# Two cross-attentions on eight cores: weight chunks loaded ahead of x, a second set of PSUM banks for the second weight product, and a new order of calls on every engine

## The chip, the cores and the metric

One Trainium2 chip, all eight cores, each with its own two of the sixteen batches and its own copy of the weights. The cores don't exchange data. The time is that of the slowest core, in device microseconds (us). Engines: PE is TensorE, DVE is VectorE, ACT is ScalarE, POOL is GpSimd, SP is SyncE, which here only issues DMAs.

## The reference, cut to what matters

x is (16, 256, 512), the two contexts are (16, 256, 256), all weights and values are float32.

```python
def _cma(x1, x2, ...):                      # once for context a, once for context v
    x1n, x2n = _ln(x1, ln1_g, ln1_b), _ln(x2, ln2_g, ln2_b)
    q, k, v = x1n @ Wq + bq, x2n @ Wk + bk, x2n @ Wv + bv
    attn = softmax(einsum('bqe,bke->bqk', q, k) * e ** -0.5)
    return einsum('bqk,bke->bqe', attn, v) @ Wo + bo
output = out_a + out_v + text               # text is x
residual = output
return _ln(output, ln_g, ln_b) @ fc_W + fc_b + residual
```

## The kernel before, in words

Each core holds its two batches as four row tiles of 128 (`TILES`), two per batch. m is 0 or 1 for the two contexts, b for the two batches; a scores index k from 0 to 3 is (m, b).

The weights are joined on the chip. qk0 and qk1 hold, in four chunks of 128 rows each (385 KB a chunk), the transposed Wk, bk, bq and the transposed Wq side by side. `joined_weights(m, e)` adds chunk e's part of Wq times Wk into four PSUM banks (`M_banks[m]`): four matmuls with 258 columns, each of which runs as two instructions. After the fourth chunk ACT's `hi_M` writes each bank scaled as a rounded copy M_hi, DVE's `lo_M` writes what the rounding left as M_lo, and ACT's `query_product` reads the bank once more for a bias term; a bank is free after that. ACT's `bias_product` does the like with the qk chunks themselves. POOL's `sum_bias_products` and `sum_products` add these products up, three adds of 514 columns and one of 257 for each m, and TensorE's `key_term(m)` reduces the sum over the partitions.

x is normalised by DVE and POOL: `x_moments(b)` (two statistics, two aggregations), POOL's `rstd_x(b)`, DVE's `norm_x(b)`. TensorE's `turn_z1(b)` transposes it in eight instructions, four column blocks k with two row tiles each, into `z1T_banks`; ACT's `hi_z1` and DVE's `lo_z1` write it as high and low parts. `project_batch(k, b)` multiplies M of m = 0 with one batch, twelve matmuls of 256 columns in three passes (high with high, high with low, low with high); `project(k)` does M of m = 1 with both batches at once, 512 columns. `ctx_moments`, `rstd_ctx`, `norm_ctx`, `turn_z2` and `evict_z2` do for the contexts what is done for x. `scores`, `row_max`, `exp_biases`, `exp`, `invert`, `normalise`, `turn_probs`, `evict_probs` are the softmax and its transposition. `output_weights(i)` joins Wv and Wo in the same way from the vo loads, with `hi_WA`, `lo_WA` and a bias row (`output_row`, `shift_row`) behind it, `context` and `output` apply it, and `residual`, `y_moments`, `centre_y`, `turn_y`, `hi_y`, `lo_y`, `linear`, `result` and `store` are the last layer, by row tile. `constant_row(0)` and `constant_row(1)` spread the two bias rows over the partitions; TensorE's `turn_y(2)` waits for the second one's eviction (`rows_ready`), as the bank is the same. `hi_fc`, `lo_fc` and `linear_row` prepare the last matrix from the 1 MB load of `load_fc`.

Nothing plans at run time. Each engine has one list of calls, written out by hand at the end of its block, and runs it in that order; semaphores hold a call until what it needs is there. A call that waits holds everything behind it in the list of its engine. All loads are issued by SP in the order of its list onto one hardware queue, which 16 DMA engines serve.

Eight PSUM banks exist, four named `prod`, four named `turn`. Before the change both joined products use the four `prod` banks one after the other, so the second one's first matmuls wait for the evictions of the first:

```python
M_banks = (prod, prod)
z1T_banks = turn
...
if m == 1 and e == 0:
    pe.wait_ge(query_products, j + 1)
```

The lists of before are the removed and kept lines of the diff below. TensorE starts with `warm_up`, eleven matmuls on a tile of ones, each of two instructions.

## Time and profile before

| what | value |
|---|---|
| time before, median of 3 runs | 100.23 us (100.1 to 113.94) |
| profiled execution, time | 100.22 us |
| its span on the slowest core (core 5) | 98.3 us; all cores 97.5 to 98.3 |
| granted TensorE clock, mean of every core | 1.000 |
| busy share of the span | PE 94%, PEld 74%, DVE 60%, ACT 42%, POOL 30% |
| read from HBM | 9.48 MB, almost all of it in the first 35 us |

The span runs from a core's first to its last instruction; the rest of the time lies around it. A line of a timeline holds neighbouring instructions of one kind: start, length, engine, line, operation, output and inputs, shape, count. Matmuls are pipelined, so a group's length reaches some tenths of a microsecond into the next group; start to start is the safer measure. L275 is the helper behind all matmuls that aren't transposes, so matmuls are told apart by what they write and read (prod<-qk are joined weights, turn<-z1T,M projections), and L527 is the helper behind all of ACT's copies. A bracket at the end says how long the engine idled before and what ended it.

### The profile page before, as it was taken

What the parts mean: (1) busy time and instruction counts of PE and PEld (TensorE: products, weight loads), DVE (VectorE), ACT (ScalarE), POOL (GpSimd) and SP (SyncE); (2) the same over time, 40 slices, a digit from 0 to 9 for tenths busy, and PEclk for the clock granted to TensorE, in tenths of its full rate; (3) what the DMA queues carried; (4) which work ended last, traced back from release to release, by engine and by line L of the source; (5) the groups of instructions that cost most, each with busy time, mean ns of one, the idle gap of its engine ahead of it and who ended that gap; (6) DMA issues with size and microseconds to landing.
All of it is one profiled execution on the core that took longest, in us unless ns stands there. A gap on an engine that the chain in (4) does not pass through costs nothing.

```text
span 98.3 us, 1350 instructions; the slowest of 8 cores (97.5 to 98.3 us)
## 1 busy us (share of the span) xinstructions
PE 92.5 (94%) x452; PEld 73.0 (74%) x452; DVE 59.3 (60%) x128; ACT 41.6 (42%) x92; POOL 29.8 (30%) x44
## 2 busy tenths in 40 slices
PE   5993999998999999999999999999999999999990
PEld 5983688987978888765684646488878888788880
DVE  1006458595685899954329999996326656553331
ACT  5112259407088850047972996144532040642000
POOL 6001100496229192000000000001384993498000
DMA  0989989999999500000000000000000000011332
GB/s 16 299 210 324 283 262 306 331 380 299 301 348 298 208 1 0 0 7 0 0 0 0 0 0 0 0 0 0 7 0 0 0 0 0 0 54 56 113 122 92
DMA packets 4477, 10.62 MB, mean 108 GB/s; under 512 B 499, under 2 KB 755, under 8 KB 4470
## 3 DMA queue, kind: packets, MB, share of 16 engines
q1 hardware_dynamic: 4326, 10.51, 33.7%
q8 instruction: 4, 0.07, 0.3%
q10 hardware_dynamic: 144, 0.02, 0.1%
q14 instruction: 3, 0.02, 0.1%
HBM read 9.48 MB, written 1.05 MB: 107 GB/s over the span
## 4 chain that ended last, share of the span: by engine, by line
PE 79%; DVE 8%; DMA 7%; POOL 2%; issue 1%; ACT 0%; SPq 0%; POOLq 0%
PE prod L275 37%; PE turn L275 35%; DMA x_in<-in_x_dram 7%; DVE z1T L701 1%; DVE z L745 1%; DVE ctx_bn L737 1%; DVE x_bn L723 1%; PE turn L305 1%; PE turn L358 1%; POOL ctx_rstd L975 1%; DVE z L731 1%; PE prod L358 1%; PE prod L443 1%; PE prod L404 1%; PE turn L404 1%; PE turn L443 1%
## 5 line engine op out<-in xcount | busy, mean ns | idle before, releaser
L275 PE MATMUL prod<-qk 128*128 128x258 f32 x64 | 15.1, 384 | 1.5 <-DMA qk<-in_qk_dram 1.5
L275 PEld LDWEIGHTS prod<-qk 128*128 128x128 f32 x64 | 11.7, 190 | 3.3 <-DMA qk<-in_qk_dram 1.9
L275 PE MATMUL turn<-z1T,M 128*128 128x256 f32 (+1 forms) x72 | 12.3, 326 | 0.4 <-DVE z1T L701 0.4
L275 PEld LDWEIGHTS turn<-z1T,M 128*128 128x128 f32 x72 | 10.5, 188 | 1.8 <-issue 0.6
L954 POOL TENSOR_TENSOR row_parts<-c_row,row_parts 128x512 fp32r<-128x512 f32 x1 | 1.3, 1268 | 30.9 <-ACT row_parts L527 30.9
L957 POOL TENSOR_TENSOR u_prod<-u_prod 128x514 f32<-128x514 f32 x6 | 7.1, 1190 | 4.4 <-ACT u_prod L527 4.1
L275 PE MATMUL turn<-vo 128*128 128x512 f32 x16 | 7.3, 597 | 0.0
L527 ACT ACTIVATE z1T<-turn 128x256 fp32r<-128x256 f32 (+1 forms) x10 | 3.6, 433 | 8.4 <-PE turn L305 6.8
L275 PE MATMUL prod<-vo 128*128 128x512 f32 x16 | 7.2, 592 | 0.0
L527 ACT ACTIVATE u_prod<-qk 128x257 f32<-128x257 f32 x8 | 3.9, 522 | 6.0 <-DMA qk<-in_qk_dram 6.0
L275 PE MATMUL turn<-fc,M 128*128 128x512 f32 x24 | 6.1, 403 | 0.0
L795 DVE SCALAR_TENSOR_TENSOR c_row<-vo,c_row 128x512 f32<-128x512 f32 x8 | 6.0, 750 | 0.1
L275 PE MATMUL prod<-WA,z1T 128*128 128x512 f32 x24 | 6.0, 400 | 0.0
L701 DVE TENSOR_TENSOR z1T<-turn,z1T 128x256 fp32r<-128x256 f32 (+1 forms) x10 | 4.2, 472 | 3.0 <-ACT z1T L527 3.0
L275 PE MATMUL prod<-fc,M 128*128 128x256 f32 (+1 forms) x36 | 6.0, 320 | 0.0
L275 PE MATMUL turn<-WA,z1T 128*128 128x512 f32 x24 | 5.9, 395 | 0.0
L1008 POOL TENSOR_TENSOR x_in<-x_in,c_row 128x512 f32<-128x512 f32 x4 | 5.1, 1292 | 2.2 <-ACT c_row L527 2.2
L275 PE MATMUL turn<-ones 128*128 128x128 f32 x22 | 4.7, 404 | 1.1 <-DVE ones L856 1.1
L1013 POOL TENSOR_TENSOR z<-z,f_row 128x512 f32<-128x512 f32 x4 | 5.1, 1297 | 1.9 <-ACT f_row L527 1.9
L275 PEld LDWEIGHTS prod<-fc,M 128*128 128x128 f32 x36 | 5.1, 188 | 0.5
L275 PEld LDWEIGHTS turn<-WA,z1T 128*128 128x128 f32 x24 | 4.5, 188 | 1.1
L275 PEld LDWEIGHTS turn<-ones 128*128 128x128 f32 x22 | 4.5, 314 | 1.1 <-DVE ones L856 1.1
(119 smaller groups left out, 168.0 us busy)
## 6 DMA issues: line engine op xcount, KB each, us to landing
qk<-in_qk_dram SPq DMA_DIRECT2D x8, 385.0 KB, 10.5
vo<-in_vo_dram SPq DMA_DIRECT2D x4, 770.0 KB, 16.4
x_in<-in_x_dram SPq DMA_DIRECT2D x2, 512.0 KB, 8.5
fcW<-in_L_xattn_fc_W_dram SPq DMA_DIRECT2D x1, 1024.0 KB, 17.4
out_dram<-z SPq DMA_DIRECT2D x3, 256.0 KB, 2.1
z<-in_ctx_dram SPq DMA_DIRECT2D x1, 512.0 KB, 13.3
z<-in_fside_BxSxS_dram SPq DMA_DIRECT2D x1, 512.0 KB, 14.7
out_dram<-z SPq DMA_DIRECT2D x2, 128.0 KB, 1.7
```

What stands on the lines that cost most here:

```text
L275: return nc.tensor.matmul(out, l, r, start=start, stop=stop)
L305: last = nc.tensor.transpose(z1T_banks[k][:, n * P:(n + 1) * P], z1[:, n, k * P:(k + 1) * P], ident[:])
L358: last = nc.tensor.transpose(z2T_banks[k][:, n * P:(n + 1) * P], z2[:, m, n, j * P:(j + 1) * P], ident[:])
L404: last = nc.tensor.transpose(s_banks[k][:, kt * S + t * P:kt * S + (t + 1) * P], probs[:, k, t, kt * P:(kt + 1) * P], ident[:])
L443: last = nc.tensor.transpose(y_banks[n][:, c * P:(c + 1) * P], yn[:, n, c * P:(c + 1) * P], ident[:])
L527: return nc.scalar.activation(out, in_, ACT.Identity if "bias" in kw else ACT.Copy, **kw)
L701: return nc.vector.tensor_tensor(out, in_, h.bitcast(F32), ALU.subtract)
L795: nc.vector.scalar_tensor_tensor(c_row[:], vo[m][:, e, KW:], vo[m][:, e, BV:BV + 1], c_row[:], ALU.mult, ALU.add).then_inc(c_parts, 1)
L954: return nc.gpsimd.tensor_tensor(out, in_, h.bitcast(F32), ALU.subtract)
L957: return nc.gpsimd.tensor_tensor(out, a, b, ALU.add)
L1008: nc.gpsimd.tensor_tensor(x_in[:, n, :], x_in[:, n, :], c_row[:], ALU.add).then_inc(res_ready, 1)
L1013: nc.gpsimd.tensor_tensor(y[:, n, :], y[:, n, :], f_row[:], ALU.add).then_inc(yf_ready, 1)
```

## The change

SP loads all four qk0 chunks before x of batch 0, three qk1 chunks before x of batch 1, and the last matrix and vo1 ahead of vo0. The second joined product gets the `turn` banks, the z1 transposes the `prod` banks, and all later uses of banks are exchanged to fit. The wait for the query products stands in `turn_z1(0)` instead of `joined_weights(1, 0)`. DVE's `shift_row` waits for `hi_WA` instead of the matmuls. Each engine's list has a new order, with the same calls in it. The diff:

```diff
--- before.py
+++ after.py
@@ -67,16 +67,16 @@
         prod = [ctx.enter_context(nc.psum_tensor(f"prod{k}", [P, 512], F32)) for k in range(4)]
         turn = [ctx.enter_context(nc.psum_tensor(f"turn{k}", [P, 512], F32)) for k in range(4)]
 
-        M_banks = (prod, prod)
-        z1T_banks = turn
-        t_banks = turn
-        u_banks, r_bank = (turn[3], prod[2]), prod[3]
-        z2T_banks = (turn[2], turn[3], prod[0], prod[1])
-        s_banks = (turn[0], turn[1], prod[2], prod[3])
-        WA_banks = (turn[2], turn[3], prod[0], prod[1])
-        row_banks = (prod[3], turn[3])
-        o_banks = (turn[0], prod[2], turn[1], prod[3])
-        y_banks = (turn[2], prod[0], turn[3], prod[1])
+        M_banks = (prod, turn)
+        z1T_banks = prod
+        t_banks = prod
+        u_banks, r_bank = (prod[3], turn[2]), turn[3]
+        z2T_banks = (prod[2], prod[3], turn[0], turn[1])
+        s_banks = (prod[0], prod[1], turn[2], turn[3])
+        WA_banks = (prod[2], prod[3], turn[0], turn[1])
+        row_banks = (turn[3], prod[3])
+        o_banks = (prod[0], turn[2], prod[1], turn[3])
+        y_banks = (prod[2], turn[0], prod[3], turn[1])
 
 
         vo = [sb(f"vo{m}", [P, EC, W_COLS]) for m in (0, 1)]
@@ -247,25 +247,27 @@
 
 
             load_qk(0, 0)
-            load_x(0)
             load_qk(0, 1)
             load_qk(0, 2)
             load_qk(0, 3)
-            load_x(1)
+            load_x(0)
             load_qk(1, 0)
             load_qk(1, 1)
+            load_qk(1, 2)
+            load_x(1)
+            load_qk(1, 3)
             load_ctx(0)
-            load_qk(1, 2)
-            load_qk(1, 3)
+            load_biases()
             load_ctx(1)
-            load_biases()
+            load_fc()
+            load_vo(1, 0)
+            load_vo(1, 1)
             load_vo(0, 0)
             load_vo(0, 1)
-            load_vo(1, 0)
-            load_vo(1, 1)
-            load_fc()
-            for n in range(4):
-                store(n)
+            store(0)
+            store(1)
+            store(2)
+            store(3)
             sp.wait_ge(stored, 16 * (TILES + 1))
 
 
@@ -278,8 +280,6 @@
 
                 pe.wait_ge(qk_loaded[m][e], 16)
                 for j in range(DC):
-                    if m == 1 and e == 0:
-                        pe.wait_ge(query_products, j + 1)
                     at = slice(KW + j * P, KW + (j + 1) * P)
                     last = mm(M_banks[m][j][:, 0:KW], qk[m][:, e, at], qk[m][:, e, 0:KW], e == 0, e == EC - 1)
                     if e == EC - 1:
@@ -300,6 +300,8 @@
             def turn_z1(b):
                 pe.wait_ge(ident_ready, 1)
                 for k in range(DC):
+                    if b == 0:
+                        pe.wait_ge(query_products, k + 1)
                     for n in range(b * T, (b + 1) * T):
                         pe.wait_ge(z1_ready, n + 1)
                         last = nc.tensor.transpose(z1T_banks[k][:, n * P:(n + 1) * P], z1[:, n, k * P:(k + 1) * P], ident[:])
@@ -464,56 +466,56 @@
             warm_up()
             joined_weights(0, 0)
             joined_weights(0, 1)
-            turn_z1(0)
             joined_weights(0, 2)
             joined_weights(0, 3)
+            joined_weights(1, 0)
+            joined_weights(1, 1)
+            turn_z1(0)
+            joined_weights(1, 2)
+            joined_weights(1, 3)
             project_batch(0, 0)
             project_batch(1, 0)
-            joined_weights(1, 0)
-            joined_weights(1, 1)
             turn_z1(1)
             project_batch(0, 1)
             project_batch(1, 1)
             key_term(0)
-            joined_weights(1, 2)
             turn_z2(0)
             turn_z2(1)
-            joined_weights(1, 3)
-            scores(0)
-            scores(1)
+            row_terms()
             project(2)
             project(3)
+            turn_z2(2)
             key_term(1)
-            row_terms()
-            turn_z2(2)
+            scores(0)
             turn_z2(3)
             row_term_columns()
+            scores(1)
+            scores(2)
             output_weights(0)
-            scores(2)
             scores(3)
             output_weights(1)
+            output_weights(2)
             turn_probs(0)
+            output_weights(3)
             turn_probs(1)
-            output_weights(2)
             turn_probs(2)
-            turn_probs(3)
-            output_weights(3)
             context(0)
             context(2)
+            turn_probs(3)
             context(1)
             context(3)
+            output(0)
             constant_row(0)
-            output(0)
             output(1)
             output(2)
+            constant_row(1)
             turn_y(0)
             output(3)
-            constant_row(1)
             turn_y(1)
             linear(0)
             turn_y(2)
+            turn_y(3)
             linear(1)
-            turn_y(3)
             linear(2)
             linear(3)
 
@@ -622,76 +624,80 @@
 
 
             load_vectors()
-            bias_product(0, 0)
-            bias_product(0, 1)
-            for k in range(DC):
-                hi_z1(0, k)
-            bias_product(0, 2)
             hi_M(0, 0)
             hi_M(0, 1)
             hi_M(0, 2)
             hi_M(0, 3)
+            bias_product(0, 0)
+            bias_product(0, 1)
             query_product(0, 0)
             query_product(0, 1)
+            bias_product(0, 2)
             query_product(0, 2)
             query_product(0, 3)
             bias_product(0, 3)
-            for k in range(DC):
-                hi_z1(1, k)
+            hi_z1(0, 0)
+            hi_z1(0, 1)
+            hi_z1(0, 2)
+            hi_z1(0, 3)
             bias_product(1, 0)
             bias_product(1, 1)
-            evict_t(0)
-            evict_t(1)
             bias_product(1, 2)
-            bias_product(1, 3)
-            evict_z2(0)
-            evict_z2(1)
             hi_M(1, 0)
             hi_M(1, 1)
             hi_M(1, 2)
-            hi_M(1, 3)
+            bias_product(1, 3)
+            hi_z1(1, 0)
+            hi_z1(1, 1)
+            hi_z1(1, 2)
+            hi_z1(1, 3)
             query_product(1, 0)
             query_product(1, 1)
+            hi_M(1, 3)
+            hi_fc(0)
             query_product(1, 2)
             query_product(1, 3)
-            hi_fc(0)
+            evict_z2(0)
+            evict_t(0)
             hi_fc(1)
+            evict_t(1)
             row_terms()
+            hi_fc(2)
+            evict_z2(1)
             evict_z2(2)
             evict_z2(3)
             exp(0)
+            hi_WA(0)
             exp(1)
-            hi_fc(2)
+            exp(2)
+            normalise(0)
             hi_fc(3)
-            normalise(0)
+            hi_WA(1)
+            exp(3)
+            hi_WA(2)
             normalise(1)
-            hi_WA(0)
-            exp(2)
-            exp(3)
+            normalise(2)
             evict_probs(0)
             evict_probs(1)
-            hi_WA(1)
-            normalise(2)
+            evict_probs(2)
+            hi_WA(3)
             normalise(3)
-            evict_probs(2)
+            hi_c(0)
             evict_probs(3)
-            hi_WA(2)
-            hi_WA(3)
-            hi_c(0)
             hi_c(1)
+            hi_c(2)
             hi_row(0)
-            hi_c(2)
+            hi_row(1)
+            constant_row(0)
             hi_c(3)
-            constant_row(0)
-            hi_row(1)
             centre_y(0)
+            centre_y(1)
             hi_y(0)
-            centre_y(1)
             hi_y(1)
+            centre_y(2)
+            centre_y(3)
             constant_row(1)
-            centre_y(2)
             hi_y(2)
-            centre_y(3)
             hi_y(3)
 
 
@@ -815,7 +821,7 @@
 
                 k = WA_ORDER[i]
                 m, j = divmod(k, D2C)
-                dve.wait_ge(WA_full, i + 1)
+                dve.wait_ge(WA_hi_done, i + 1)
                 dve.wait_ge(c_parts, 2 * EC + i)
                 nc.vector.scalar_tensor_tensor(c_row[:], WA_banks[k][:], vcol("ln2_b", m, j), c_row[:], ALU.mult,
                                                ALU.add).then_inc(c_parts, 1)
@@ -866,82 +872,86 @@
             constants()
             scaled_gains()
             x_moments(0)
-            norm_x(0)
-            for k in range(DC):
-                lo_z1(0, k)
             lo_M(0, 0)
             lo_M(0, 1)
+            norm_x(0)
             lo_M(0, 2)
             lo_M(0, 3)
             x_moments(1)
+            lo_z1(0, 0)
+            lo_z1(0, 1)
+            lo_z1(0, 2)
+            lo_z1(0, 3)
+            ctx_moments(0)
             norm_x(1)
-            for k in range(DC):
-                lo_z1(1, k)
-            ctx_moments(0)
-            key_term(0)
-            norm_ctx(0)
-            ctx_moments(1)
             lo_M(1, 0)
             lo_M(1, 1)
+            lo_z1(1, 0)
+            lo_z1(1, 1)
+            lo_z1(1, 2)
+            lo_z1(1, 3)
+            norm_ctx(0)
             lo_M(1, 2)
             lo_M(1, 3)
+            key_term(0)
+            linear_row(0)
+            linear_row(1)
+            ctx_moments(1)
+            norm_ctx(1)
+            lo_fc(0)
+            key_term(1)
+            evict_t(2)
             row_max(0)
-            norm_ctx(1)
-            row_max(1)
+            lo_fc(1)
+            row_terms()
+            evict_t(3)
             output_row(0, 0)
             output_row(0, 1)
+            linear_row(2)
             output_row(0, 2)
+            row_max(1)
+            exp_biases(0)
+            row_max(2)
             output_row(0, 3)
-            key_term(1)
-            evict_t(2)
-            evict_t(3)
-            row_terms()
-            exp_biases(0)
+            linear_row(3)
+            row_max(3)
+            output_row(1, 0)
             exp_biases(1)
             invert(0)
+            exp_biases(2)
+            exp_biases(3)
+            output_row(1, 1)
+            lo_fc(2)
+            output_row(1, 2)
             invert(1)
-            lo_fc(0)
+            output_row(1, 3)
             lo_WA(0)
-            lo_fc(1)
-            row_max(2)
-            exp_biases(2)
-            row_max(3)
-            exp_biases(3)
-            output_row(1, 0)
-            invert(2)
-            output_row(1, 1)
-            invert(3)
-            output_row(1, 2)
-            output_row(1, 3)
             shift_row(0)
             lo_WA(1)
             shift_row(1)
-            lo_fc(2)
+            invert(2)
+            invert(3)
+            lo_WA(2)
+            lo_WA(3)
             lo_fc(3)
-            linear_row(0)
-            linear_row(1)
-            linear_row(2)
-            linear_row(3)
-            lo_WA(2)
             shift_row(2)
-            lo_WA(3)
             shift_row(3)
             lo_c(0)
             lo_c(1)
             lo_c(2)
             lo_c(3)
             residual(0)
+            residual(1)
             y_moments(0)
-            residual(1)
             y_moments(1)
+            lo_y(0)
             residual(2)
-            lo_y(0)
             y_moments(2)
             residual(3)
+            y_moments(3)
             lo_y(1)
-            y_moments(3)
+            lo_y(2)
             result(0)
-            lo_y(2)
             result(1)
             lo_y(3)
             result(2)
@@ -1015,9 +1025,9 @@
 
             constants()
             rstd_x(0)
-            rstd_x(1)
             sum_bias_products(0)
             sum_products(0)
+            rstd_x(1)
             rstd_ctx(0)
             sum_bias_products(1)
             rstd_ctx(1)
@@ -1025,16 +1035,17 @@
             lo_row(0)
             residual_row(0)
             residual_row(1)
+            lo_row(1)
+            residual_row(2)
             rstd_y(0)
-            residual_row(2)
-            lo_row(1)
+            residual_row(3)
+            add_linear_row(0)
+            add_linear_row(1)
             rstd_y(1)
-            residual_row(3)
+            add_linear_row(2)
             rstd_y(2)
-            add_linear_row(0)
+            add_linear_row(3)
             rstd_y(3)
-            for n in range(1, 4):
-                add_linear_row(n)
 
 
 # ---- launch: two batches for each of eight cores, the weights repeated ----
```

## Rows read from the trace of the kernel before

**Rows 1.** Windows on core 5: stretch, length, busy us (count) per engine, clock, DMA, GB/s

```profile
5.56:31.90 26.34, 24.25 (x143) 20.82 (x142) 16.11 (x46) 11.98 (x30) 9.42 (x13) 1.00 0.98 310
31.90:71.05 39.15, 39.15 (x165) 27.29 (x165) 29.88 (x58) 21.21 (x51) 4.43 (x5) 1.00 0.04 14
```

**Rows 2.** Timeline of TensorE, core 5, 5 to 30 us

```profile
5.56 1.91 PE L275 MATMUL prod<-qk 128*128 128x258 f32 x8
8.95 2.01 PE L275 MATMUL prod<-qk 128*128 128x258 f32 x8 [1.48 <-DMA qk<-in_qk_dram]
...
12.21 3.65 PE L275 MATMUL prod<-qk 128*128 128x258 f32 x16
15.64 3.33 PE L275 MATMUL turn<-z1T,M 128*128 128x256 f32 x24
18.82 3.64 PE L275 MATMUL prod<-qk 128*128 128x258 f32 x16
22.30 1.04 PE L305 MATMUL turn<-ident,z 128*128 128x128 f32 x8
23.70 3.06 PE L275 MATMUL turn<-z1T,M 128*128 128x256 f32 x24 [0.37 <-DVE z1T L701]
...
26.97 1.99 PE L275 MATMUL prod<-qk 128*128 128x258 f32 x8
29.06 1.09 PE L358 MATMUL turn<-ident,z 128*128 128x128 f32 x8
```

**Rows 3.** Chain that ended last, core 5: start, us, what

```profile
43.10 0.88 PE prod L358 x8
...
83.61 2.81 PE turn L275 x12
```

**Rows 4.** Timeline of SP's queue, core 5: issues of loads

```profile
1.65 1.54 SPq L218 DMA_DIRECT2D qk<-in_qk_dram  x3
3.23 0.45 SPq L221 DMA_DIRECT2D x_in<-in_x_dram  x1
...
7.41 0.57 SPq L225 DMA_DIRECT2D z<-in_fside_BxSxS_dram  x1
```

**Rows 5.** DMA issues, core 5: qk0 chunk 3, x batch 1, ctx 1; us to landing

```profile
qk<-in_qk_dram SPq DMA_DIRECT2D x1, 385.0 KB, 9.6
...
x_in<-in_x_dram SPq DMA_DIRECT2D x1, 512.0 KB, 10.6
...
z<-in_fside_BxSxS_dram SPq DMA_DIRECT2D x1, 512.0 KB, 14.7
```

**Rows 6.** DMA issues, core 6: x batch 1, us to landing

```profile
x_in<-in_x_dram SPq DMA_DIRECT2D x1, 512.0 KB, 11.2
```

**Rows 7.** Timeline of VectorE, core 5

```profile
7.65 1.29 DVE L723 BATCH_NORM_STATS2 x_bn<-x_in 128x6 f32<-128x512 f32 x2 [2.62 <-DMA x_in<-in_x_dram]
...
10.34 1.00 DVE L731 TENSOR_SCALAR z<-x_in,x_mv,x_rstd 128x512 f32<-128x512 f32 x2 [1.19 <-POOL x_rstd L975]
...
15.10 1.79 DVE L704 SCALAR_TENSOR_TENSOR M<-prod,g1s,M 128x258 fp32r<-128x258 f32 x4 [1.51 <-ACT M L527]
...
19.46 2.54 DVE L731 TENSOR_SCALAR z<-x_in,x_mv,x_rstd 128x512 f32<-128x512 f32 x2 [1.16 <-POOL x_rstd L975]
23.13 1.42 DVE L701 TENSOR_TENSOR z1T<-turn,z1T 128x256 fp32r<-128x256 f32 x4 [1.13 <-ACT z1T L527]
...
82.75 0.69 DVE L835 TENSOR_TENSOR z<-prod,x_in 128x512 f32<-128x512 f32 x1 [0.69 <-PE prod L275]
```

**Rows 8.** Timeline of GpSimd, core 5

```profile
19.39 3.75 POOL L957 TENSOR_TENSOR u_prod<-u_prod 128x514 f32<-128x514 f32 x3
```

**Rows 9.** Timeline of ScalarE, core 5

```profile
16.27 1.57 ACT L527 ACTIVATE u_prod<-prod,vec 128x257 f32<-128x257 f32 x4
...
84.14 0.60 ACT L527 ACTIVATE f_row<-turn 128x512 f32<-128x512 f32 x1
84.61 0.73 ACT L527 ACTIVATE z2T<-z,y_mv 128x512 f32<-128x512 f32 x1
```

## The prediction

> **What bounds the kernel now.** I read the windows by stage first. From 5.56 to 31.90 us TensorE is busy 24.25 of 26.34 us, and from 31.90 to 71.05 us it is busy all 39.15 us [rows 1]; the reader should see that whatever can be won lies ahead of 31.90 us. The profiled execution took 100.22 us with a span of 98.3, so 1.92 us lie around the span; it stands 0.01 us from the median of 100.23, and the sum below is made against 100.22.
>
> The second view is TensorE's own timeline of the first 32 us, where I measure from start to start: two chunks of joined weights (sixteen 258-column instructions) take 3.48 us from 18.82 to 22.30, 1.74 each, and eight transposes take 0.88 back to back by the chain [rows 2, 3]. Four holes come out. The first chunk starts at 5.56 and is done at 7.30, the second starts at 8.95: 1.65 us, put down to the weight DMA. It is done at 10.69, and the next chunk starts at 12.21 with eight transposes between: 1.52 - 0.88 = 0.64, for z1 of batch 0. From 22.30 (the end of the two chunks at 18.82) to 23.70 eight transposes take 1.40 instead of 0.88: 0.52, the turn through ScalarE and VectorE. The chunk ahead of the z2 transposes starts at 26.97 and ends at 28.71; the transposes start at 29.06: 0.35. Together 3.16 us. Thus no order of calls with this work and this warm-up gets below 100.22 - 3.16 = 97.1 us.
>
> **The change, part by part.**
>
> *Loads.* The four qk0 chunks now stand ahead of x batch 0, so x, until now second, is fifth. The first five transfers are the same set in both orders, so the fifth lands when it did: qk0 chunk 3 is the last of the three issues that begin at 1.65 and take 1.54 together, so it was issued at about 2.7 and landed 9.6 later, at 12.3 [rows 4, 5]. That is now x batch 0's time. The sixth was x batch 1, at 3.23 + 10.6 = 13.8; the sixth is now qk1 chunk 0. It has 0.13 MB less up to its end (a qk chunk is 385 KB, half of x 512), which at the 310 GB/s of that stage [rows 1] is 0.4 us: 13.4 by bytes, 13.8 by count. On core 6 the sixth took 11.2 [rows 6], 0.6 more: up to 14.4. The twelfth, ctx 1, lands at 7.41 + 14.7 = 22.1 either way. The ninth, now x batch 1, lies midway between the sixth and the twelfth, about 18.0.
>
> *qk0.* The second transfer landed by 7.6 even as the larger x (VectorE's first x statistics start at 7.65 [rows 7]), so chunk 1 is at most 0.3 us late for 7.30. Four chunks take 6.96 and end at 12.5, or 12.8 with that wait. The 1.65 and the 0.64 go.
>
> *qk1, chunk 0: what is late next.* TensorE wants it at 12.5, it lands at 13.4 to 13.8 on core 5, up to 14.4 on core 6. This is a new hole of 0.9 to 1.9 us, and it absorbs the 0.3. The slowest core sets the time, so I take 13.8.
>
> *Banks and the moved wait.* Before, qk1's first matmuls waited for the products of qk0's banks; at 18.82 they start without a recorded wait [rows 2], so removing it gains nothing by itself; it only allows the order. The wait now stands in the first z1 transposes, with two qk1 chunks and both projections queued behind it. x at 12.3, statistics and rstd 2.69 (7.65 to 10.34), normalising 1.0, the last two lo_M 0.9 (1.79 for four), one product 0.4 (1.57 for four) [rows 7, 9]: about 17.3. TensorE gets to the fourth column block at 13.8 + 3.48 + 0.66 = 17.9. It is hidden by 0.6, and costs that much more as x is later relative to qk1.
>
> *VectorE's queue.* x_moments(1) now stands ahead of lo_z1(0). x batch 1 at 18.0 + 1.5 of statistics + 0.57 from the first lo_z1's start at 23.13 to the projection at 23.70 [rows 2, 7] gives 20.1. TensorE arrives at 13.8 + 3.48 + 0.88 + 3.48 = 21.6. Hidden by 1.5.
>
> *GpSimd's queue.* rstd_x(1) now waits behind sum_products(0). The last bias product is ready at about 17.8; three adds took 3.75 and the fourth is half as wide, 4.4 in all, so with about 1.0 of its own (part of the 2.69) rstd_x(1) ends near 23.3, and norm_x(1) near 24.3 to 24.5. TensorE turns batch 1 at 21.6 + 3.15 (twenty-four 256-column instructions, 15.64 to 18.82) = 24.8. Hidden by 0.3 to 0.5, if norm_x(1) takes 1.0. It took 1.00 for batch 0 with GpSimd idle, and 2.54 for batch 1 with the adds from 19.39 beside it [rows 7, 8]. I take 1.0 to 1.2, since the adds are now over before it starts; the upper end costs 1.3 - 0.4 = about 1.0 us. The Trainium skill, "SBUF — State Buffer", section "Who interferes with whom", says that a VectorE instruction in a two-port mode and a GpSimd instruction exclude each other for a whole instruction; by that rule the new place of norm_x(1) is quiet but for rstd_ctx(0), and the later norm_ctx(1), released together with sum_products(1), is not. The trace agrees so far with the 1.00 and 2.54.
>
> *The sum.* The second batch's projection starts at 13.8 + 3.48 + 0.88 + 3.48 + 3.15 + 0.88 + 0.52 = 26.2, where I keep the 0.52 turn because its chain is the same. It was 23.70. Behind it two qk1 chunks are gone (3.48), and the 0.35 before the z2 transposes goes, since VectorE's normalising is then ahead. Change: 2.5 - 3.48 - 0.35 = -1.3, so 98.9 us. With 13.4 it is 98.5, with 14.4 it is 99.5.
>
> *The middle.* fc now lands thirteenth, 1.05 MB after 22.1, at about 25.5; ScalarE needs it near 27, in front of the last two query products. row_terms moves ahead of the projections and the scores behind them: the same instructions in another order. The second z2 transposes come behind project(3) at about 37.8; norm_ctx(1) before them starts at about 34 and is four instructions half as wide as the two of norm_x(1); at that one's slowed pace (2.54 for as many columns) it ends at 36.5, and if the adds hold up each of the four, at about 38: between 0 and 0.5, I take 0. The softmax chain (maxima, biases, exponentials, normalising) has three output_weights calls instead of two between the first scores and the first turned probabilities; walking the queues I find over 1 us of slack there, so 0. shift_row's new wait is for the instruction that lo_WA ahead of it already waits for: 0. Loads of vo are used after 44 us: 0.
>
> *The end.* turn_y(2) waits for the second constant row, whose eviction now stands behind centre_y(2) and centre_y(3). After output(3): residual 0.69, moments some 0.9 (half of 1.29, and the aggregation), centring 0.73, eviction 0.60, hand-overs 0.2 = 3.1. TensorE has turn_y(1), half of 0.88, and linear(0) 2.81 in that time = 3.25 [rows 3, 7, 9]. So 0, and 0.5 at worst. A gain here is excluded, as TensorE has no hole there now.
>
> **Rivals.**
> *Weights in time (97.1 to 98.1).* If qk1 chunk 0 lands before 12.5, only the 0.52 turn stays: 97.6. For it: its 2.49 MB take 8.0 us at 310 GB/s, which from the second issue at 1.65 would end at 9.7. Against it: the sixth came at 13.8 or later.
> *The gain is spent again (99.5 to 101).* norm_x(1) meets GpSimd work (1.0), norm_ctx(1) is late (0.5) or the end waits (0.5): 98.9 + 1.0 = 99.9 with the first alone. The Trainium skill's rule on the shared port (named above) speaks for the norm_ctx(1) part. Against it: GpSimd's adds are over by about 22.3 by the estimate above.
> *Slower: VectorE stuck behind x batch 1.* x_moments(1) sits in front of lo_z1(0), so every microsecond by which that load lands after 19.5 stops TensorE ahead of the first projection. The gain is gone when it lands at 20.8, and 23.1 gives 102.5. For it: the load fell from sixth to ninth in the queue. Against it: it would need 9.3 us for three transfers, where six took 8.3.
> *The change does not do what it says:* the wait for query products only moves to the first transposes. If x lands 2 us later than 12.3 it costs 1.4 and gives 100.3; it is counted in the second rival.
>
> **How the numbers follow.** Forecast, a hole at qk1 chunk 0 of 0.9 to 1.9: 0.56. Weights in time: 0.20. Gain spent again: 0.17. Slower: 0.07. The predicted time is 98.9. The range 97.4 to 100.2 leaves out half of the fast rival and the upper part of the last two. A difference of 2% (2.0 us) is about what a measurement of this kernel can tell from no change. Faster by over 2% means below 98.2: nearly all of the fast rival and the early part of the forecast, 0.28. Slower by over 2% (above 102.2): 0.05. Within 2%: 0.67.
>
> **What would show it.** In the profile after: TensorE's idle by a qk DMA at about 12.5, 1 us or so, instead of at 7.3; eight qk0 groups without a hole; the first projection near 21.6 with no VectorE wait; norm_x(1) at 1.0 to 1.2 us; no hole from 30 us on. Wrong if the qk hole is absent or over 2 us, if the chain runs through x_bn, x_rstd or u_prod, or if TensorE idles behind 38 us.

## The result, and the profile after

The changed kernel took 113.06 us, the median of four executions (112.88 to 113.38), against 100.22 for the kernel before: a ratio of 1.129 with a 95% interval of 1.126 to 1.132. Forecast were 98.9 us and a range of 97.4 to 100.2. The profiled execution took 113.08 us with a span of 111.3.

The page's busy shares show no new wait: TensorE is busy in nearly every slice. The row below them is the one that differs from before, where each core's mean granted clock was 1.000.

```profile
PE   6999989999999999999999999999999999999990
...
PEclk9999888888888888888888888888888888888888
```

The cores' view says the same of all eight:

```profile
core 0: 110.5 us, clock 0.829
...
core 5: 111.3 us, clock 0.831
...
die 0 (median of its cores): 110.6 us, clock 0.828
die 1 (median of its cores): 111.0 us, clock 0.831
```

The windows of the opening (columns as in [rows 1]; the third number from the end is the granted clock) show when it happens; three of core 0, then two of core 5:

```profile
9.00:9.50 0.50, 0.50 (x4) 0.45 (x3) 0.00 (x0) 0.00 (x0) 0.00 (x0) 1.00 0.79 250
9.50:10.00 0.50, 0.50 (x4) 0.44 (x3) 0.00 (x0) 0.00 (x0) 0.00 (x0) 0.96 1.04 334
10.00:10.50 0.50, 0.50 (x3) 0.42 (x2) 0.00 (x0) 0.00 (x0) 0.00 (x0) 0.81 0.92 367
...
10.50:11.00 0.50, 0.50 (x4) 0.45 (x3) 0.00 (x0) 0.00 (x0) 0.00 (x0) 1.00 0.97 299
11.00:11.50 0.50, 0.50 (x4) 0.42 (x3) 0.00 (x0) 0.00 (x0) 0.00 (x0) 0.82 1.04 359
```

The granted clock goes from 1.00 (2.4 GHz) to 0.81, a level between the two known ones (1.00, and 0.50 for 1.2 GHz), while TensorE multiplies the first weights, and stays there to the end. Cores 0 to 3 fall between 9.25 and 10.0 us, cores 4 and 5 at about 11, cores 6 and 7 at 12.2. In every execution whose clocks are on record two neighbours, (0,1), (2,3), (4,5) or (6,7), have fallen together or not at all; I call two that have a fallen pair. One fallen pair is enough for the price, as the slowest core sets the time. Executions of one kernel differ in whether a pair has fallen, so times with and without one are given apart below.

TensorE's timeline of the changed kernel (core 5, from this execution), and then the same kernel in an execution of 99.61 us of a later run (f1 below), in which no pair fell (core 1, the slowest there):

```profile
5.91 8.00 PE L277 MATMUL prod<-qk 128*128 128x258 f32 x32
14.23 4.52 PE L277 MATMUL turn<-qk 128*128 128x258 f32 x16 [0.32 <-DMA qk<-in_qk_dram]
...
19.64 4.41 PE L277 MATMUL turn<-qk 128*128 128x258 f32 x16
23.64 3.60 PE L277 MATMUL prod<-z1T,M 128*128 128x256 f32 x24
...
35.44 6.47 PE L277 MATMUL prod<-z1T,M 128*128 128x512 f32 x24
41.74 0.70 PE L360 MATMUL turn<-ident,z 128*128 128x128 f32 x4
...
50.48 4.37 PE L277 MATMUL prod<-vo 128*128 128x512 f32 x8
54.68 2.28 PE L277 MATMUL turn<-z2T,tT 128*128 128x256 f32 x8
...
105.11 3.37 PE L277 MATMUL turn<-fc,M 128*128 128x256 f32 x24
```

```profile
5.91 7.81 PE L277 MATMUL prod<-qk 128*128 128x258 f32 x32
14.34 3.75 PE L277 MATMUL turn<-qk 128*128 128x258 f32 x16 [0.62 <-DMA qk<-in_qk_dram]
...
18.79 3.65 PE L277 MATMUL turn<-qk 128*128 128x258 f32 x16
22.09 3.20 PE L277 MATMUL prod<-z1T,M 128*128 128x256 f32 x24
...
26.53 3.08 PE L277 MATMUL prod<-z1T,M 128*128 128x256 f32 x24 [0.37 <-DVE z1T L707]
...
32.63 5.71 PE L277 MATMUL prod<-z1T,M 128*128 128x512 f32 x24
38.40 0.66 PE L360 MATMUL turn<-ident,z 128*128 128x128 f32 x4
...
45.72 3.60 PE L277 MATMUL prod<-vo 128*128 128x512 f32 x8
49.15 1.89 PE L277 MATMUL turn<-z2T,tT 128*128 128x256 f32 x8
...
92.11 2.98 PE L277 MATMUL turn<-fc,M 128*128 128x256 f32 x24
```

Both reach the second product at the same time, 14.23 and 14.34. From there to the last matrix's last part it is 90.88 us against 77.77: 13.11 of the 13.47 us between the two executions, and 0.5 more is in that last part. The longer time lies in the instructions, not between them: TensorE is busy 90.64 us of the one stretch and 77.33 of the other. The same schedule thus takes 99.6 at one clock and 113.1 at the other. Before, the last part started at 92.72, 0.61 later than in the lower timeline, which is all that the two executions of 100.22 and 99.61 differ by.

### The profile page after: what moved, and what is told of

Its sections match the earlier page's. It is cut to its first block, busy times and chain, and to the rows that moved or that the text cites. A ratio compares the mean times of both kernels' runs of the same rounds, so it can differ in the third digit from the quotient of the medians.

```text
span 111.3 us, 1352 instructions; the slowest of 8 cores (110.3 to 111.3 us)
## 1 busy us (share of the span) xinstructions
PE 106.9 (96%) x452; PEld 84.3 (76%) x452; DVE 56.4 (51%) x128; ACT 42.0 (38%) x92; POOL 29.6 (27%) x44
## 4 chain that ended last, share of the span: by engine, by line
PE 84%; DMA 10%; SPq 2%; DVE 1%; issue 0%; ACT 0%
PE prod L277 39%; PE turn L277 37%; DMA qk<-in_qk_dram 10%; SPq L218 1%; PE prod L307 1%; PE prod L360 1%; PE turn L360 1%; PE turn L406 1%; PE prod L406 1%; PE prod L445 1%; PE turn L445 1%; DVE z L858 0%; DVE z1T L707 0%; SPq L221 0%; ACT z1T L529 0%
## 5 line engine op out<-in xcount | busy, mean ns | idle before, releaser
L277 PE MATMUL prod<-z1T,M 128*128 128x256 f32 (+1 forms) x72 | 13.5, 351 | 0.2 <-DVE z1T L707 0.2
L277 PEld LDWEIGHTS prod<-z1T,M 128*128 128x128 f32 x72 | 11.9, 219 | 1.8 <-issue 0.7
L277 PE MATMUL turn<-qk 128*128 128x258 f32 x32 | 8.9, 442 | 0.3 <-DMA qk<-in_qk_dram 0.3
L277 PEld LDWEIGHTS turn<-qk 128*128 128x128 f32 x32 | 6.9, 222 | 2.0 <-DMA qk<-in_qk_dram 0.8
L277 PE MATMUL prod<-qk 128*128 128x258 f32 x32 | 8.0, 413 | 0.0
L277 PEld LDWEIGHTS prod<-qk 128*128 128x128 f32 x32 | 6.7, 213 | 1.0
L277 PE MATMUL turn<-fc,M 128*128 128x256 f32 (+1 forms) x36 | 6.8, 350 | 0.0
L277 PE MATMUL prod<-fc,M 128*128 128x512 f32 x24 | 6.7, 437 | 0.0
L277 PEld LDWEIGHTS turn<-fc,M 128*128 128x128 f32 x36 | 5.9, 220 | 0.5
L707 DVE TENSOR_TENSOR z1T<-prod,z1T 128x256 fp32r<-128x256 f32 (+1 forms) x10 | 4.2, 469 | 4.1 <-ACT z1T L529 4.1
## 6 DMA issues: line engine op xcount, KB each, us to landing
z<-in_ctx_dram SPq DMA_DIRECT2D x1, 512.0 KB, 13.8
```

The lines of the kernel that those rows point to most:

```text
L277: return nc.tensor.matmul(out, l, r, start=start, stop=stop)
L707: return nc.vector.tensor_tensor(out, in_, h.bitcast(F32), ALU.subtract)
```

## The experiments

Theory: the opening of the changed kernel, real weights without a stop, is what makes pairs fall. Rivals: a busy TensorE does it whatever it multiplies; the new hole or the order of loads does it; or it hangs on the chip alone. The runs went over four chips, B to E, with the kernel before beside them on each; A stands for the chip of the result above, whose number is not on record, so it may be one of the four. The table counts executions and pairs (on A before's four executions have times only, and the one of 113.9 counts as fallen).

| kernel | chip | executions with a fallen pair | pairs fallen | us without / with one |
|---|---|---|---|---|
| before | A, B, C, D, E | 1/4, 1/25, 0/14, 2/27, 0/23 | 4/356 (B to E) | 100.1–102.8 / 113.9–115.3 |
| after | A | 4/4 | 16/16 | – / 112.9–113.4 |
| after (c1, f1) | D | 2/4, 4/6 | 6/40 | 99.6–100.3 / 112.0–113.6 |
| after, hole behind chunk 0 (e1; f2) | B; D | 4/4; 6/7 | 8/16; 12/28 | 100.1 / 112.8–113.9 |
| after, hole behind chunk 1 (e7) | C | 5/6 | 7/24 | 103.2 / 112.9–113.5 |
| after, x second (e2) | B | 4/10 | 4/40 | 100.2–101.9 / 113.6–114.3 |
| after, x third (e8) | C | 7/12 | 8/48 | 100.7–102.2 / 112.8–115.3 |
| after, zeros in the first product (e5) | C | 4/4 | 8/16 | – / 111.9–112.2 |
| after, zeros in six of eight chunks (f3) | D | 5/6 | 5/24 | 99.6 / 110.8–112.0 |
| after, transposes ahead of qk1 (e9) | D | 1/5 | 2/20 | 104.4–105.0 / 117.3 |
| before, qk0 chunks first (e6; again) | C; D | 0/4; 1/2 | 0/16; 1/8 | 106.8–107.2 / 120.1 |
| before, x third (e10) | D | 1/12 | 1/48 | 100.7–102.7 / 115.6 |
| before, hole filled with weights (e3; f4; g2) | B; D; E | 4/10; 7/8; 8/14 | 6/40; 7/32; 9/56 | 100.5–101.0 / 114.2–115.6 |
| before, hole filled with ones (e4; g1) | B; E | 1/10; 0/12 | 2/40; 0/48 | 100.4–103.7 / 114.9 |

**The first hole of before, filled (e3, e4).** After chunk 0, TensorE gets either the same four matmuls of real weights again, into `turn` banks that are overwritten later, or eight matmuls of ones:

```diff
             joined_weights(0, 0)
+            for j in range(DC):     # e3
+                mm(turn[j][:, 0:KW], qk[0][:, 0, KW + j * P:KW + (j + 1) * P], qk[0][:, 0, 0:KW], True, True)
+            for j in range(8):      # e4, in place of e3's
+                mm(turn[j % 4][:, 0:P], ones[:], ones[:], True, True)
             joined_weights(0, 1)
```

> The kernel before the change, with its 1.65 us hole filled: after the first chunk TensorE repeats that chunk's four matmuls into the four idle turn banks (nothing reads them). Nothing else is changed, and the hole covers the 1.74 us. Theory A: the clock falls to 0.81 near 10 us and the time is 112 to 115 us. Theory B: clock 1.00, 100 to 100.5 us.

> As the run with the filled hole, but the filler is eight of the warm-up's matmuls on the tile of ones (sixteen instructions, some 1.7 us). If the fall goes by what the matmuls switch, so by their data, the clock stays at 1.00 and the time at 100 to 100.5 us; if it goes by TensorE being busy alone, clock 0.81 and 112 to 115 us. Theory B: clock 1.00, 100 to 100.5 us.

Where no pair fell neither changed the time: 0.9994 (0.9979 to 1.001) and 0.9974 (0.9934 to 1.0014). With weights 4 of 10 executions had a fallen pair, with ones 1 of 10, before 1 of 25. The direction is the theory's, the numbers too small to settle it. So both were run again, weights on chips D and E, ones on chip E:

> The kernel before with its first hole filled by four repeated matmuls of the first weights into banks that are written later. Theory: at least as many pairs fall as in the kernel before on this chip, fewer than in the changed kernel; fast executions within 0.3% of before. Rival: as many as before.

> The kernel before with its first hole filled by eight matmuls of ones (sixteen instructions). Theory (the fall hangs on what the matmuls multiply, not on TensorE being busy): executions with a fallen pair are as rare as in the kernel before beside it, 0 to 3 of 10, and clearly rarer than with real weights in the same place. Rival (busy TensorE without a hole is enough): as many fall as with real weights in the hole, 7 of 8 if it is the last chip again. An execution without a fallen pair takes 100.3 to 101.0 us, one with 114 to 115.5.

> The kernel before with its first hole filled by four matmuls of the first weight chunk (eight instructions), beside the ones. Theory: more executions have a fallen pair than of the kernel before and of the filling with ones; on the last chip it was 7 of 8 against 1 of 10. Rival: all three fall alike, and the last chip's 7 of 8 hung on something that changed during that call.

On D it was 7 of 8 against 1 of 10 of before beside it (the text gave fewer pairs than in the changed kernel: a miss, 7 of 32 against 4 of 24); on E 8 of 14 with weights, 0 of 12 with ones, 0 of 23 before. Over these three chips that is 19 of 32 with weights, 1 of 22 with ones and 3 of 75 before. Ones and weights fill the same hole, so a busy TensorE alone is not what does it. The two fillings differ in shape as well as in data, eight instructions of 258 columns and sixteen of 128; a filling with zeros or ones in the shape of the weights was not run. The profiled execution with weights on E had one fallen pair. TensorE's timelines show the filled hole, with weights on core 1 of that execution, then with ones on core 5 of e4; the windows from 9 to 11 and 11 to 13 us are of the execution with weights, core 0, core 1 and core 2 in this order:

```profile
5.75 1.91 PE L275 MATMUL prod<-qk 128*128 128x258 f32 x8
7.50 1.90 PE L275 MATMUL turn<-qk 128*128 128x258 f32 x8
9.24 2.15 PE L275 MATMUL prod<-qk 128*128 128x258 f32 x8
...
5.91 2.43 PE L275 MATMUL prod<-qk 128*128 128x258 f32 x8
8.18 1.95 PE L275 MATMUL turn<-ones 128*128 128x128 f32 x16
9.96 1.91 PE L275 MATMUL prod<-qk 128*128 128x258 f32 x8
```

```profile
9.00:11.00 2.00, 1.91 (x8) 1.68 (x9) 1.00 (x2) 0.51 (x1) 0.46 (x1) 0.91 1.00 319
11.00:13.00 2.00, 2.00 (x14) 1.76 (x13) 0.99 (x3) 1.41 (x5) 0.00 (x0) 0.81 0.99 245
...
9.00:11.00 2.00, 2.00 (x10) 1.69 (x9) 0.85 (x2) 0.37 (x1) 0.91 (x2) 0.89 1.00 302
11.00:13.00 2.00, 2.00 (x13) 1.81 (x12) 1.05 (x4) 1.31 (x5) 0.00 (x0) 0.81 0.92 256
...
9.00:11.00 2.00, 2.00 (x11) 1.58 (x9) 0.81 (x3) 0.36 (x1) 0.92 (x2) 1.00 0.94 284
11.00:13.00 2.00, 1.94 (x14) 1.64 (x14) 1.16 (x4) 1.38 (x5) 0.00 (x0) 1.00 1.00 300
```

Cores 0 and 1 fall together near 10 us; core 2, on the same die and as busy, keeps 1.00. This is the kernel before with its first hole filled, and it pays 14 us.

**Zeros in place of weights (e5, f3).**

```diff
-                    last = mm(M_banks[m][j][:, 0:KW], qk[m][:, e, at], qk[m][:, e, 0:KW], e == 0, e == EC - 1)
+                    l, r = (zero[:, 0:P], zero[:]) if m == 0 else (qk[m][:, e, at], qk[m][:, e, 0:KW])
+                    last = mm(M_banks[m][j][:, 0:KW], l, r, e == 0, e == EC - 1)
```

> The changed kernel, but the matmuls of the first joined product read a tile of zeros on both sides (so that product is zero and the output is not the reference's); they are as many, as large and as closely packed, and still wait for the weight chunks. Theory A1 (the clock falls by what the dense matmuls switch, their data): no pair of cores falls below 10 to 14 us, where all fell in the changed kernel; with the second product and the rest on real or constant data, clock 1.00 to the end and 97 to 98.5 us. Theory A2 (by how busy TensorE is, whatever the data): clock 0.81 from 10 to 13 us on, 113 us.

> The changed kernel with zeros in place of the weights in the whole first product and in the first two chunks of the second; the output is not the reference's, and all instructions stay. Theory (it hangs on the data): no pair falls before 20 us, as real weights are first multiplied at about 18 us; later falls are possible. Rival (the clock answers to a busy TensorE, whatever the data): pairs fall at 9 to 12.5 us, as often as in the changed kernel.

In e5's profile two pairs fell, of different dies, and its windows on core 4 show that TensorE is busy on zeros from 5 to 13 us at 1.00 and falls only after it has begun on real weights (at about 14):

```profile
core 1: 96.9 us, clock 1.000
core 2: 109.4 us, clock 0.845
...
core 5: 109.9 us, clock 0.843
core 6: 97.2 us, clock 1.000
```

```profile
5.00:9.00 4.00, 3.96 (x21) 3.08 (x20) 0.00 (x0) 0.96 (x1) 0.00 (x0) 1.00 0.98 232
...
14.00:16.00 2.00, 2.00 (x9) 1.77 (x10) 1.58 (x5) 1.27 (x3) 0.91 (x2) 1.00 1.02 361
...
17.00:18.00 1.00, 1.00 (x9) 0.87 (x8) 0.40 (x2) 0.96 (x4) 0.01 (x1) 1.00 0.95 276
18.00:19.00 1.00, 1.00 (x9) 0.92 (x8) 1.00 (x4) 1.00 (x4) 1.00 (x1) 0.87 0.88 209
```

f3's condition is `m == 0 or e < 2`, so only the last two chunks are real. Its profiled execution had no fallen pair, but the mean clock of its fallen cores tells when they fell: by an estimate 0.85 means (1 - 0.85) / (1 - 0.81) = 0.79 of the span at 0.81, so about 23 us of 110 before it. (The same sum puts the changed kernel's core 0, at 0.829, at 11 us; its windows say 9.75.) In e5's profile no core falls while it multiplies zeros, and with f3's estimate the fall comes later the later real weights begin. Zeros don't prevent it either: all executions of e5, for which the text gave 1.00 to the end, and 5 of 6 of f3 still pay.

**The holes and the loads of the changed kernel (e1, f2, e7, e2, e8).** e1 and f2 hold chunk 1 of qk0 back until chunk 2 is there, e7 holds chunk 2 until chunk 3 is; e2 and e8 load x of batch 0 second and third instead of fifth.

```diff
+                if m == 0 and e == 1:      # e7: e == 2, qk_loaded[0][3]
+                    pe.wait_ge(qk_loaded[0][2], 16)
...
             load_qk(0, 0)
+            load_x(0)                      # e2; in e8 behind load_qk(0, 1)
             load_qk(0, 1)
             load_qk(0, 2)
             load_qk(0, 3)
-            load_x(0)
```

> The changed kernel, with one wait more: the second chunk of the first product also waits until the third chunk has landed (about 8.4 us), so that TensorE has a hole of about 1 us after the first chunk, as before the change. Theory A (TensorE's granted clock falls to 0.81 because the weight matmuls now follow one another without the hole at 7.3 us): clock 1.00 to the end, and the time is the changed kernel's at full clock plus at most 1 us, 97.5 to 99.5 us. Theory B (the fall comes from something else in the change, as the second product right behind the first, or the other banks): clock 0.81 from 10 to 13 us on, 113 to 114 us.

> The changed kernel with a hole of 1 to 2 us behind chunk 0 of the first weights. Theory: at most half as many of its pairs fall as of the changed kernel's beside it. Rival (a hole has no part in it): the same share of pairs falls, at 13 to 15 us instead of 9 to 12.5.

> The changed kernel with a hole one chunk later than in the first run: chunk 2 also waits until chunk 3 has landed (about 9.9 us, a hole of some 0.8 us after two chunks). The wait for qk1 chunk 0 (13.6 us) takes the delay up, so it is free at full clock: 97 to 98.5 us where the clock stays. Theory A: fewer pairs fall than in the changed kernel (all of 16), about as many as in the first run (8 of 16). If the hole has nothing to do with it, all fall.

> The changed kernel with one load moved back: x of batch 0 second, as before the change; the engines' new lists stay. The second chunk then lands near 8.9 us and the hole of 1.65 us is back. Theory A: clock 1.00, and by the sum of the prediction with the hole at the second chunk in place of that at qk1, 98.5 to 99.5 us. Theory B: clock 0.81, 113 to 115 us.

> The changed kernel with x of batch 0 loaded third, between qk0 chunks 1 and 2. Chunk 2 lands fourth, near 10.4 us, so the hole after two chunks is about 1.3 us, and chunk 3 waits for its landing again (12.3 us, about 0.2 us). Theory A: fewer pairs fall than with one hole, since the chunks are broken up twice; where the clock stays, 97.5 to 99 us.

A hole of 1 to 2 us behind chunk 0 does not keep the clock. On B 4 of 4 executions fell, on D 6 of 7 against 4 of 6 of the changed kernel beside it, 12 of 28 pairs against 4 of 24, where the theory gave at most half as many pairs. The theory's form that the old hole had protected the kernel simply by being a hole is refuted: with it in place, and the three other chunks behind it without a stop, the fall only comes later (e1's profile: about 14 us instead of 9.3 to 12.5). With x earlier, fewer pairs fell (4 of 40, 8 of 48), but no run of the changed kernel was made on those two chips. The order of TensorE's work does not settle it alone: in the profiles of e1 and e2, both on B, TensorE's opening is nearly the same (chunk 0, a hole, the three other chunks from about 9 us, qk1 from about 14.5), yet over all executions 8 of 16 pairs fell with the one and 4 of 40 with the other. Without a fallen pair e2 took 0.9982 of before (0.9942 to 1.0021) and e8 1.009 (1.005 to 1.0129): no gain either, and above the times that the texts give (e7's one such execution, 103.24, too). In e8's profile core 0 waited 2.16 us for a chunk, until 11.05, and then ran at 0.50 from 12 to 14 us.

**The four chunks alone, with a stop behind them (e6, e9), and half of the old hole taken from before (e10).** e6 is the kernel before with the qk0 loads and calls in front and `turn_z1(0)` behind the fourth; e9 the changed kernel with `turn_z1(0)` ahead of qk1; e10 the kernel before with x third and `turn_z1(0)` behind the third chunk.

```diff
             joined_weights(0, 1)
-            turn_z1(0)
             joined_weights(0, 2)
             joined_weights(0, 3)
+            turn_z1(0)                     # e6; in e10 behind joined_weights(0, 2)
...
+            turn_z1(0)                     # e9
             joined_weights(1, 0)
             joined_weights(1, 1)
-            turn_z1(0)
```

> The kernel before with one part of the change alone: the four qk0 chunks loaded ahead of x of batch 0, and TensorE's first transposes behind the fourth chunk; banks and all other lists as before. Theory A (four chunks without a hole are enough): the clock falls to 0.81 on nearly every pair of cores near 10 us, 114 to 118 us (ScalarE's and VectorE's lists still want the transposes first, which costs about 3 us at either clock). Theory B (the fall needs the second product right behind the first, or the other banks): clock 1.00 on nearly all pairs, 102 to 104 us.

> The changed kernel with the two qk1 chunks moved behind the first z1 transposes on TensorE, nothing else. Until the fourth qk0 chunk ends (12.5 us) every engine does what it does in the changed kernel; then TensorE waits some 3 us for z1. Theory A1 (four dense chunks decide it): pairs fall to 0.81 between 9 and 13 us as in the changed kernel, 113 us and more. Theory A3 (it needs the dense weight matmuls to go on, with the second product behind the first): no fall to 0.81 by 13 us; the wait may bring the idle clock of 0.50 for some microseconds, 101 to 106 us.

> The kernel before with x of batch 0 third instead of second and its transposes behind qk0 chunk 2: the hole moves from after the first chunk to after the second and shrinks from 1.65 to about 1.3 us, and the 0.64 us at the transposes goes. By the sum 0.5 to 0.9 us less than before, 99.3 to 99.8 us, at clock 1.00 on nearly all pairs, since the dense chunks stay broken up by a hole and by transposes. If the fall comes with any stretch of two chunks, pairs fall and most runs are at 113 us.

e6 took 1.0644 (1.061 to 1.0678) and e9 1.0345 (1.0253 to 1.0437) without a fallen pair, for another reason: both make TensorE wait for z1, and then it runs at 0.50. Timeline and windows of core 0 in e6:

```profile
5.91 7.25 PE L275 MATMUL prod<-qk 128*128 128x258 f32 x32
16.20 2.12 PE L305 MATMUL turn<-ident,z 128*128 128x128 f32 x8 [3.04 <-DVE z L731]
20.08 4.50 PE L275 MATMUL turn<-z1T,M 128*128 128x256 f32 x24 [1.76 <-DVE M L704]
```

```profile
5.00:13.00 8.00, 8.00 (x38) 6.92 (x36) 0.17 (x1) 0.51 (x1) 0.00 (x0) 1.00 0.94 248
...
16.00:23.00 7.00, 4.97 (x21) 4.41 (x22) 5.29 (x14) 5.26 (x14) 0.19 (x1) 0.53 1.01 326
```

The eight transposes take twice their time there (2.12 instead of 1.04), and the twenty-four matmuls 4.34 start to start instead of some 3.2, the last of them at 1.00 again. Only 2 of 11 executions of e6 and e9 fell, although their opening multiplies the same four chunks without a stop; that misses what the theory gave. e10 gained nothing, 1.0049 (1.0 to 1.0097), where its text gave 0.5 to 0.9 us.

**The changed kernel again, on chip D (c1, f1).**

> The changed kernel as it is, beside the next three on one chip, because the first two sets of runs were on two chips. All pairs of cores fell on the chip where it was timed first. Theory A (the kernel itself makes the clock fall, on any chip): 12 to 16 of 16 pairs fall, 113 us. Theory C (that chip falls easily, and the kernel matters less): about as few as in the runs with a hole, half or fewer.

> The changed kernel as it is, on the same chip as the next three. Theory (the dense opening of real weights makes a pair of cores fall to a granted clock of 0.81 by chance, with a chance that hangs on the kernel and on the chip): some pairs fall, more than with the late chunk and more than in the kernel before; an execution with one fallen pair takes 112 to 113.5 us, one without 100.0 to 100.6. Rival (it hangs on the chip alone, so that the order of the work has no part in it): the kernel before falls as often on this chip, and the ratio is 0.99 to 1.0.

6 of 10 executions had a fallen pair, against 2 of 27 of before, so on this chip the kernel matters and it is not the chip alone. But c1's text gave 12 to 16 of 16 pairs for a kernel that falls on any chip, and 2 fell; and f1's gave more fallen pairs than with the late chunk, where it had 4 of 24 against 12 of 28. The other four executions took 99.61, 99.85, 100.05 and 100.26; before's best there was 100.28. In c1 the ratio without fallen pairs was 0.9898 with a wide interval, 0.9762 to 1.0035: no gain that is clear of noise.

## Why the prediction was wrong

**The step that failed.** It is the basis of the sum: durations were taken over from the trace of before, all at a granted clock of 1.00, and no term, rival or chance stood for another clock. At 0.81 sixteen weight instructions take 4.00 us start to start (19.64 to 23.64) instead of 3.30, and so on to the end: 13.5 us, ten times the gain that the sum was about. The slower rival named the wrong engine: VectorE did not hold up the first projection, and TensorE's only recorded wait for it behind the warm-up is 0.24 us. None of the prediction's signs of being wrong appeared either: the hole at qk1 was there, and from 38.00 us to the last part at 105.11 TensorE was busy all the time. A hint stood in the times: one of before's own three executions took 113.94, the very price. I used the median and passed over it.

**What filling the holes triggers.** The 1.65 us hole was priced as pure loss. Filling it with real weights, and changing nothing else, raised the share of executions with a fallen pair from 3 of 75 to 19 of 32 on the same chips; filling it with ones did not (1 of 22). That much is shown. That the same cause acts in the whole change is the best reading of the zeros in e5 and f3, which delay the fall; it is not shown, as putting a hole back (e1, f2) did not keep the clock.

**The schedule, where no pair fell (execution of 99.61, core 1).**
- *qk0 without a hole:* right in this execution; the first product runs through from 5.91, 6.96 long. In c1's profile (100.26 us) core 5 started at 5.05 and waited for the third and the fourth chunk, 0.7 us each.
- *The new hole at qk1 chunk 0, 0.9 to 1.9 us:* right; 5.91 + 6.96 = 12.87, and the second product starts at 14.34: 1.47. The sum took 13.8 for that start; in c1 it came at 14.93 on core 5, later even than the 14.4 at which my bound ended.
- *The moved wait and VectorE's queue:* hidden, as said; the first projection starts at 22.09 (21.6 forecast) with no recorded VectorE wait.
- *norm_x(1) and norm_ctx(1):* VectorE's timeline, and GpSimd's add beside the second:

```profile
23.20 1.01 DVE L737 TENSOR_SCALAR z<-x_in,x_mv,x_rstd 128x512 f32<-128x512 f32 x2 [0.29 <-POOL x_rstd L985]
...
27.29 1.37 DVE L751 TENSOR_SCALAR z<-z,ctx_mv,ctx_rstd 128x256 f32<-128x256 f32 x4
...
34.69 3.66 DVE L751 TENSOR_SCALAR z<-z,ctx_mv,ctx_rstd 128x256 f32<-128x256 f32 x4 [1.48 <-POOL ctx_rstd L985]
```

```profile
34.62 2.54 POOL L967 TENSOR_TENSOR u_prod<-u_prod 128x514 f32<-128x514 f32 x2
```

  norm_x(1) takes 1.01, inside the forecast 1.0 to 1.2. The same four context instructions take 1.37 alone and 3.66 beside GpSimd's adds, and end at 38.35, a third of a microsecond past the later of the two ends given; TensorE's transposes start at 38.40, where project(3) has just ended (32.63 + 5.73, as long as before's from 35.00 to 40.73), so the cost is 0.04. The Trainium skill, "SBUF — State Buffer", "Who interferes with whom", has a VectorE instruction in a two-port mode and a GpSimd instruction lock each other out; the 3.66 agrees.
- *The size of the gain:* forecast -1.3, measured -0.61 (92.72 to 92.11). 0.33 of the difference is the second projection, at 26.53 instead of 26.2, because qk1 landed later. The rest of about 0.4 lies behind it: from there to the last part it takes 65.58 us, where before's 69.02 (92.72 - 23.70) less 3.48 and 0.35 would be 65.2. Most of that is in the scores, which the sum priced at nothing as the same instructions in another order: start to start, their four groups of eight matmuls take 1.81, 1.81, 1.73 and 1.73 us, 7.08 together, where before's two groups of sixteen took 3.27 and 3.45, 6.72. The 0.61 is one execution; in c1's the second projection starts at 27.10 and the last part at 92.72, as before, so nothing was gained there.

So without a fallen pair the mechanism of the forecast was right in the main and its gain at most about half as large; the time came from something else.

**What stays open.** Why 16 of 16 pairs fell in the run of the result and 6 of 40 on D; why two neighbours fall together; why e1 and e2, so alike on TensorE, fell so differently; and why e6 and e9 fell seldom. The changed kernel and its variants met on one chip only on D.

## What to carry to other kernels

Read the granted clock of every core before anything else, and not in one execution only: a kernel that loses 13% in 10 of 14 executions and shows no gain clear of noise in the others is worse than it was. A wait in front of dense matmuls on real weights may be cheaper than filling it; try the edit that fills the hole by itself, with real data and with ones, on more than one chip. Of the versions here none beats the kernel before.

## What the hardware showed that I had not expected

- A third level of the granted clock, 0.81, reached while TensorE multiplied real weights and held to the end in every trace that has it. The Trainium skill, "TensorE: Matmul & The Clock Gate", "Part 1: The HAM clock gate", describes a peak-current limit at 13/16 that depends on the data and holds while the load lasts; 0.81, the zeros and the ones agree. It speaks of a whole die and says to budget that clock for dense matmuls on all cores. Here the measurements differ: pairs of neighbours fall, one pair of a die without the other (e5, g2), and the kernel before, with TensorE 94% busy in its profile, had no fallen pair in 89 of 93 executions.
- The price differs by kind. Start to start, eight matmuls of the vo weights take 4.20 instead of 3.43 (1.22), twenty-four of the projection with rounded operands 6.30 instead of 5.77 (1.09).
- A wait of TensorE of 3.04 us, which ended at 16.20, was followed by 0.50, its 1.2 GHz, up to 23 us (e6).
